# Two operands of a gather-attention kernel's matmuls, held over 128 partitions or over the 20 or 28 that carry data

## The chip, the cores and the metric

The kernel runs on one core of a Trainium2 chip. The metric is the time of one execution on the device, in microseconds (us); lower is better. "PE" is TensorE's matmul, "PEld" its weight load, DVE is VectorE, ACT ScalarE, POOL GpSimd, SP SyncE.

## What is computed

The reference runs four layers over 6250 nodes of 256 features, each added to its input after a layer norm: a graph adapter, a dense mixture of 6 experts, two rounds of graph attention (GAT) with one head, and a mixture of 4 experts whose router is itself a graph attention with 4 heads. The change lies in the attention, which is run three times. For one round it is:

```python
def _gat_conv(h, W_l, al, ar, b, src, dst, n):
    hp = h @ W_l
    el = hp @ al
    er = hp @ ar
    e = leaky_relu(el[src] + er[dst], 0.2)
    emax = segment_max(e, dst, num_segments=n)
    ex = exp(e - emax[dst])
    denom = segment_sum(ex, dst, num_segments=n)
    alpha = ex / denom[dst]
    return segment_sum(hp[src] * alpha[:, None], dst, num_segments=n) + b
```

There are 106,250 edges in the two one-head rounds and 131,072 in the router's.

## The kernel before

The edges are sorted by destination ahead of the attention, so that each *group* of edges belongs to one block of 128 nodes. A group is K x 128 edges: K = 2 in the one-head rounds (464 groups each) and K = 4 in the router's (304 groups). `attention` is one program for both, with a software pipeline written out by hand: `pipeline(engine, NG, parts, RING)` emits for each engine, group after group, its parts with an offset each, and semaphores order the engines.

For one group:

- POOL gathers K x 128 rows of a table in DRAM into `G` (L782), one indirect DMA for 128 edges, up to RING groups ahead (16 or 8).
- ACT writes each edge's node number as bits beside the gathered scores (`node_bits`, L911 and L912).
- PE turns scores and bits from edges on partitions to edges on columns (`turn_scores`, L802), into `pA`, which has ROWS partitions: 20 in the one-head rounds (4 for the scores and 16 bits), 28 in the router's (12 and 16). ACT copies it to `aT` in SBUF (`copies`, L901).
- PE multiplies `aT` by `sel` (`spread`): one matmul of 256 columns in a one-head round (L812), and in the router's one of 512 columns into `pT` (L816) and four into `pW` (L820). The result has, for each node of the block and each edge, the score, or a very low number if the edge is not that node's.
- DVE takes the maximum over the edges (`mt`, L1045 or L1072), then the running maximum and the factors; ACT and DVE make the weights; PE sums weighted rows into `pU` (L856 or L859); DVE adds them to `acc` (L1169 or L1156).

`sel` is a constant of the round. Both `sel` and `aT` are allocated with 128 partitions. Partitions 0 to ROWS-1 hold data; DVE sets the whole of both to zero ahead of the first group, and as only the first ROWS partitions are written afterwards, the others stay zero. The matmuls take all 128:

```python
sel, selT = sb("sel", [P, SPREADS, P], BF16), sb("selT", [P, SPREADS, ROWS], BF16)
aT = sb("aT", [P, 2, K * P], BF16)
...
c(v.memset(sel[:, :, :], 0.0))
c(v.memset(aT[:, :, :], 0.0))
```

`c(...)` is a `Chain`: each of its instructions adds one to `s_set`, and DVE waits for it before the next. PE and ACT wait for `s_set` to reach NSET before the first group.

In the router's round PE has further work that depends on none of this: `dense_product` computes parts of the last experts in f32 (two matmuls of 512 columns or four of 256 a group, each recorded as two), from group 8 to group 295 (L876 for the hidden layer, L881 for the output). In every group PE runs, in this order, `lookup` (L840), `sums` (L859), `dense_product`, `spread` (L816, L820), `turn_scores` (L802).

Another stage is referred to below, the graph adapter (`adapter`): for each 4 blocks of nodes PE runs four transposes (L1371, 128 rows), then `pA` (L1375, contraction over 128 rows, result of 64), `pB` (L1379, 128 rows), and `pO` (L1384, contraction over 64 rows).

Of the kernel before, what the change touches and what calls it, by code (L numbers as in the profile page):

```python
# [15 lines left out]
ACT = mybir.ActivationFunctionType  # L16
AX = mybir.AxisListType
F32 = mybir.dt.float32
BF16 = mybir.dt.bfloat16
# [4 lines left out]
P = 128  # L24
# [18 lines left out]
K = 4  # L43
# [583 lines left out]
def g_ge(g, n):  # L627

    return not isinstance(g, int) or g >= n
# [29 lines left out]
def attention(self, gi, H, F, table, acc, m, adst, dense=None):  # L659
# [7 lines left out]
    v = nc.vector  # L667
    one = H == 1
    NG, K = NGS[gi], KS[gi]
# [6 lines left out]
    ROWS = BIT0 + BITS  # L676
    SP0 = R - BIT0 // 2
    grp = self.grp[gi]
    ctx, sb, ps, sem = self.scope()
    with ctx:  # L680
# [1 line left out]
        pay = sb("pay", [P, 2 * PART, K, PW], I32)  # L682
        G = sb("G", [P, RING, K, RW])
        SPREADS = H if one else H + 1
        sel, selT = sb("sel", [P, SPREADS, P], BF16), sb("selT", [P, SPREADS, ROWS], BF16)
        bit = sb("bit", [P, 1], I32)
        rowf, rowb = sb("rowf", [P, 1]), sb("rowb", [P, BITS])
        rown = sb("rown", [P, 1], I32)
        aT = sb("aT", [P, 2, K * P], BF16)
        t1, t2, t3, mn = (sb(x, [P, H]) for x in ("t1", "t2", "t3", "mn"))  # L690
        dm, alpha = sb("dm", [P, RING, H]), sb("alpha", [P, RING, H])
        if one:
# [4 lines left out]
        else:  # L697
# [4 lines left out]
            z, zl, d, p = (sb(x, [P, 2, K, H]) for x in ("z", "zl", "d", "p"))  # L702
# [5 lines left out]
        if one:  # L708
            pW = [ps(f"pW{b}", [P, 512]) for b in range(2)]
            pA, pP = [ps(f"pA{b}", [ROWS, K * P], BF16) for b in range(2)], [ps(f"pP{b}", [P, 512]) for b in range(2)]  # L710
            pU = [ps(f"pU{b}", [P, 512]) for b in range(2)]
        else:
            pW = ps("pW", [P, H, K * P])
            pA, pT, pLU = [ps("pA", [ROWS, (H + 1) * P], BF16)], ps("pT", [P, K * P]), ps("pLU", [P, 512])
# [18 lines left out]
        s_bits, s_sel = sem("s_bits"), sem("s_sel")  # L733
# [4 lines left out]
                sem(x) for x in ("s_ST", "s_L", "s_z", "s_d", "s_p", "s_split", "s_S", "s_rhs", "s_au", "s_near",  # L738
                                 "s_Lcopied"))
        block = ctx.enter_context(nc.Block())  # L740
        NSET = 35 if one else 39

        @block.sync
        def _(sp):
# [42 lines left out]
        def _(pe):  # L787
# [4 lines left out]
            pe.wait_ge(s_sel, 3)  # L792
            pe.wait_ge(s_set, NSET)

# [96 lines left out]
        def _(act):  # L891
            a = nc.scalar
            act.wait_ge(s_sel, 2)
            a.activation(sel[0:ROWS, :, :].rearrange("r h p -> r (h p)"), pA[0][:, 0:SPREADS * P], ACT.Copy).then_inc(s_sel, 1)
            act.wait_ge(s_set, NSET)

            def copies(g, j, turn):
                act.wait_ge(s_A, g + 1)
                if g_ge(g, 2):
                    act.wait_ge(s_W, g - 1)  # L900
                a.activation(aT[0:ROWS, j % 2, :], pA[j % len(pA)][:, 0:K * P], ACT.Copy).then_inc(s_aT, 1)  # L901

            def node_bits(g, j, turn):

# [94 lines left out]
            if one:  # L999
                pipeline(act, NG, [(0, score), (0, rescale), (2, copies), (3, node_bits), (-2, copy_weights), (0, weights)], RING)  # L1000
            else:
                pipeline(act, NG, [(0, dense_drain), (1, near), (2, copies), (0, rescale), (-1, weights), (0, dense_gelu),
                                   (1, distances), (3, node_bits)], RING)

        @block.vector
        def _(dve):
            c = Chain(dve, s_set)
            c(v.tensor_copy(rown[:, :], self.rowid[:, :]))
            c(v.memset(selT[:, :, :], 0.0))
            c(v.memset(rowb[:, :], 0.0))  # L1010
            c(v.memset(sel[:, :, :], 0.0))
            c(v.memset(aT[:, :, :], 0.0))
            for n in range(7):
                c(v.tensor_scalar(bit[:, 0:1], rown[:, :], n, 1, ALU.logical_shift_right, ALU.bitwise_and))
                c(v.tensor_copy(rowf[:, :], bit[:, 0:1]))
# [10 lines left out]
            if not one:  # L1026
# [4 lines left out]
                v.memset(tabs[:, :, :, :, :], 0.0)  # L1031
            assert c.n == NSET, c.n
            group_block = [dve.alloc_register(f"block_{self.uid}_{j}") for j in range(RING)]
# [1257 lines left out]
```

## Time and profile before

| | us |
|---|---|
| median of 3 runs | 8177.62 |
| lowest, highest | 8170.98, 8179.65 |
| the profiled execution's own time | 8179.65 |
| its span in the profile | 8177.9 |
| one-head round, first layer | from about 3446 to 4650 of the span |
| one-head round, second layer | from about 4830 to 5990 |
| router's round | from 6357 to about 7950 |

The profile is one execution. A row of the windows view gives, for a stretch of the span, how long each engine was busy (and how many instructions it ran), the mean granted clock of TensorE as a share of full speed, the busy share of the DMA engines, and GB/s. The granted clock is at any time one of two levels, 1.2 GHz (0.50) or 2.4 GHz (1.00); a value between is a mean over the stretch.

### The profile page before, as it was taken

To read this page: it belongs to the slowest core of one execution; us is meant where nothing else is said; L and a number is where in the kernel's file an instruction comes from. 1 tells how busy PE (TensorE), PEld (TensorE's weight loads), DVE (VectorE), ACT (ScalarE), POOL (GpSimd) and SP (SyncE) were. 2 spreads that over 40 slices of the span, in tenths; PEclk is the share of its full clock that TensorE was granted. 3 is DMA by queue.
4 is the path that set the end of the run, shared out by engine and by line. 5 is a ranking of instruction groups with operands and counts; after the bars stand their busy time and mean duration, and the time that the engine had idled before them with its cause. 6 is when DMAs were issued, how large, how long until landed. Compare 5 with 4: busy or idle time off the path is not lost. (4 is left out here: it accounts for less than half of the span.)

```text
span 8177.9 us, 116177 instructions
## 1 busy us (share of the span) xinstructions
PE 4396.1 (54%) x22490; PEld 2786.9 (34%) x22610; DVE 5392.1 (66%) x18777; ACT 3584.6 (44%) x11436; POOL 5852.7 (72%) x6709
## 2 busy tenths in 40 slices
PE   0000008915269992466666656666612677777768
PEld 0000007912135551344444434444411344444435
DVE  9999308913112221577777767777741899999987
ACT  0000003401012220277777547777721688888872
POOL 2777777777777777777777777777777777777750
PEclk9999999956589996699999979999966799999989
DMA  5111111200010000134434323444310211111113
GB/s 160 26 25 26 24 22 42 47 2 3 2 29 1 1 1 1 51 107 108 108 108 108 84 74 107 108 108 108 107 29 5 41 28 27 28 27 28 28 32 117
DMA packets 476255, 426.34 MB, mean 52 GB/s; under 512 B 269726, under 2 KB 409876, under 8 KB 475668
## 3 DMA queue, kind: packets, MB, share of 16 engines
q0 software_dynamic: 214016, 282.62, 15.0%
q1 hardware_dynamic: 224020, 120.13, 5.4%
q10 hardware_dynamic: 37632, 17.48, 0.9%
q14 instruction: 428, 3.51, 0.1%
q8 instruction: 159, 2.61, 0.1%
HBM read 341.50 MB, written 78.72 MB: 51 GB/s over the span
## 5 line engine op out<-in xcount | busy, mean ns | idle before, releaser
L438 POOL DMA_INDIRECT pay_sorted<-pay,pos x1856 | 1857.5, 1001 | 667.6 <-issue 291.9
L782 POOL DMA_INDIRECT G<-tab_gat,pay x1856 | 1788.9, 964 | 591.4 <-issue 559.0
L782 POOL DMA_INDIRECT G<-tab_rt,pay x1216 | 1154.4, 949 | 427.5 <-issue 298.0
L275 POOL DMA_INDIRECT attr_sorted<-rows,pos x832 | 841.4, 1011 | 389.2 <-issue 253.1
L856 PE MATMUL pU<-G,PM 128*128 128x257 f32 x3712 | 994.0, 391 | 2.5 <-DVE acc L1169 2.4
L802 PE MATMUL pA<-identb,G 128*20 128x128 bf16 (+1 forms) x3072 | 388.5, 226 | 943.8 <-DMA G<-tab_gat,pay 810.6
L901 ACT ACTIVATE aT<-pA 20x256 bf16<-20x256 bf16 (+1 forms) x1232 | 519.2, 421 | 527.3 <-PE pA L802 517.8
L1072 DVE TENSOR_REDUCE mt<-pW 128x4 f32<-128x2048 f32 x304 | 694.5, 2285 | 14.3 <-PE pW L820 12.9
L856 PEld LDWEIGHTS pU<-G,PM 128*128 128x128 f32 x3712 | 652.6, 196 | 59.0 <-ACT PM L953 3.0
L802 PEld LDWEIGHTS pA<-identb,G 128*20 128x20 bf16 (+1 forms) x3072 | 163.9, 92 | 1451.7 <-DMA G<-tab_gat,pay 1196.7
L323 ACT ACTIVATE rows<-lo 128x16 f32<-128x16 f32 x52 | 11.6, 229 | 1138.4 <-DMA attr_sorted<-rows,pos 1078.8
L947 ACT ACTIVATE e<-pW,adst 128x256 f32<-128x256 f32 x928 | 431.2, 465 | 172.9 <-DVE mt L1045 127.0
L1045 DVE TENSOR_REDUCE mt<-pW 128x1 f32<-128x256 f32 x928 | 390.7, 421 | 124.8 <-PE pW L812 116.9
L1673 DVE TENSOR_TENSOR t<-pO,BL 128x1024 f32<-128x1024 f32 (+1 forms) x78 | 90.7, 1163 | 573.7 <-PE pO L1620 573.6
L1657 ACT ACTIVATE H<-pH,B 128x512 f32<-128x512 f32 (+1 forms) x312 | 206.5, 662 | 593.0 <-PE pH L1609 592.1
L1169 DVE SCALAR_TENSOR_TENSOR acc<-acc,alpha,pU 128x257 f32 x928 | 442.6, 477 | 25.9 <-issue 17.4
L962 ACT ACTIVATE PT<-e,bias 128x256 f32<-128x256 f32 x928 | 456.5, 492 | 0.7 <-DVE e L1161 0.7
L1161 DVE SCALAR_TENSOR_TENSOR e<-e 128x256 f32<-128x256 f32 x928 | 397.7, 429 | 36.9 <-ACT e L947 2.9
L928 ACT ACTIVATE Nm<-iota,pay 128x128 bf16<-128x128 f32 x1216 | 383.2, 385 | 0.0
L828 PE MATMUL pP<-ident,PT 128*128 128x128 f32 x1856 | 364.3, 279 | 0.0
L336 PE MATMUL turned<-ident,gsum 128*1 128x128 f32 x24 | 5.6, 411 | 632.7 <-DVE gsum L406 632.7
L953 ACT ACTIVATE PM<-pP 128x256 f32<-128x256 f32 x928 | 332.0, 358 | 8.5 <-PE pP L828 7.8
(327 smaller groups left out, 11639.2 us busy)
## 6 DMA issues: line engine op xcount, KB each, us to landing
pay_sorted<-pay,pos POOLq DMA_INDIRECT x1856, 2.1
G<-tab_gat,pay POOLq DMA_INDIRECT x1856
G<-tab_rt,pay POOLq DMA_INDIRECT x1216, 2.4
expert_parts<-pos SPq DMA_DIRECT2D x144, 128.0 KB, 1.7
yl<-expert_parts SPq DMA_DIRECT2D x36, 512.0 KB, 3.8
attr_sorted<-zattr SPq DMA_DIRECT2D x1, 16896.0 KB, 53.4
rows<-attr_sorted ACTq DMA_DIRECT2D x256, 66.0 KB
attr_sorted<-rows,pos POOLq DMA_INDIRECT x832, 2.2
```

Source lines behind the costliest of these rows:

```text
L275: pool.indirect_dma_start(out=self.attr_sorted, out_offset=bass.IndirectOffsetOnAxis(ap=pos0[:, t:t + 1], axis=0), in_=rows[:, j, k, :], i ...
L438: pool.indirect_dma_start(out=out, out_offset=bass.IndirectOffsetOnAxis(ap=self.pos[g][:, lo + n:lo + n + 1], axis=0), in_=self.pay[g][:, ...
L782: pool.indirect_dma_start(out=G[:, j, k, 0:R], out_offset=None, in_=table, in_offset=bass.IndirectOffsetOnAxis(ap=pay[:, g % (2 * PART), k ...
L802: ins = nc.tensor.transpose(pA[j % len(pA)][:, k * P:(k + 1) * P], parts[:, k, 0:ROWS], self.identb[:, :])
L856: ins = nc.tensor.matmul(u[:, 0:F], PM[:, j % 2, k * P:(k + 1) * P], G[:, j, k, 0:F], start=(k == 0), stop=(k == K - 1))
L901: a.activation(aT[0:ROWS, j % 2, :], pA[j % len(pA)][:, 0:K * P], ACT.Copy).then_inc(s_aT, 1)
L947: a.activation(e[:, j % 2, :], pW[j % 2][:, 0:K * P], ACT.Identity, bias=ad).then_inc(s_y, 1)
L962: a.activation(PT[:, s, :], e[:, s, :], ACT.Exp, bias=bias[:, j % 4:j % 4 + 1]).then_inc(s_PT, 1)
L1045: v.tensor_reduce(mt, pW[s][:, 0:K * P], AX.X, ALU.max).then_inc(s_max, 1)
L1072: v.tensor_reduce(mt, pW[:, :, :], AX.X, ALU.max).then_inc(s_max, 1)
L1161: v.scalar_tensor_tensor(e[:, j % 2, :], e[:, j % 2, :], SLOPE, e[:, j % 2, :], ALU.mult, ALU.max).then_inc(s_e, 1)
L1169: v.scalar_tensor_tensor(ac, ac, alpha[:, j, 0:1], pU[j % 2][:, 0:F], ALU.mult, ALU.add).then_inc(s_acc, 1)
```

## The change

`sel` and `aT` are allocated with ROWS partitions in place of 128, so the three matmuls that read them (L812, L816, L820) contract over 20 or 28 rows. The two memsets that made the other partitions zero are gone, and NSET is two less. The copies into both tiles write what they wrote before.

```diff
@@ attention
-        sel, selT = sb("sel", [P, SPREADS, P], BF16), sb("selT", [P, SPREADS, ROWS], BF16)
+        sel, selT = sb("sel", [ROWS, SPREADS, P], BF16), sb("selT", [P, SPREADS, ROWS], BF16)
@@
-        aT = sb("aT", [P, 2, K * P], BF16)
+        aT = sb("aT", [ROWS, 2, K * P], BF16)
@@
-        NSET = 35 if one else 39
+        NSET = 33 if one else 37
@@ scalar
-            a.activation(sel[0:ROWS, :, :].rearrange("r h p -> r (h p)"), pA[0][:, 0:SPREADS * P], ACT.Copy).then_inc(s_sel, 1)
+            a.activation(sel[:, :, :].rearrange("r h p -> r (h p)"), pA[0][:, 0:SPREADS * P], ACT.Copy).then_inc(s_sel, 1)
@@ copies
-                a.activation(aT[0:ROWS, j % 2, :], pA[j % len(pA)][:, 0:K * P], ACT.Copy).then_inc(s_aT, 1)
+                a.activation(aT[:, j % 2, :], pA[j % len(pA)][:, 0:K * P], ACT.Copy).then_inc(s_aT, 1)
@@ vector
-            c(v.memset(sel[:, :, :], 0.0))
-            c(v.memset(aT[:, :, :], 0.0))
```

## Rows read from the trace of the kernel before

**Rows 1.** The page, part 1: busy us of each engine, share of the span, instructions
```profile
PE 4396.1 (54%) x22490; PEld 2786.9 (34%) x22610; DVE 5392.1 (66%) x18777; ACT 3584.6 (44%) x11436; POOL 5852.7 (72%) x6709
```

**Rows 2.** Windows: first one-head round, second, the router's round
```profile
core 0: us, PE busy (x) PEld busy (x) DVE busy (x) ACT busy (x) POOL busy (x), PEclk, DMA share, GB/s
3440.00:4710.00 1270.00, 809.11 (x4340) 526.61 (x4341) 991.64 (x3936) 872.03 (x3270) 951.94 (x1000) 0.95 0.38 103
...
4900.00:6000.00 1100.00, 693.58 (x3873) 447.00 (x3872) 869.52 (x3445) 791.96 (x2998) 825.51 (x859) 0.99 0.39 106
...
6355.00:7950.00 1595.00, 1153.02 (x6765) 631.25 (x6885) 1484.95 (x6419) 1274.61 (x3740) 1154.36 (x1216) 0.94 0.17 29
```

**Rows 3.** Waits in the first one-head round: total us, times, longest
```profile
PEld pA L802 <- DMA G<-tab_gat,pay: 588.6, 428, 3.1
...
POOL G L782 <- issue: 277.5, 911, 0.3
```

**Rows 4.** Windows of 40 us in the first one-head round
```profile
3480.00:3520.00 40.00, 27.91 (x144) 18.00 (x144) 30.76 (x122) 28.42 (x109) 30.47 (x32) 0.91 0.38 104
4080.00:4120.00 40.00, 24.88 (x142) 15.84 (x141) 32.45 (x130) 29.68 (x112) 30.39 (x32) 1.00 0.39 105
```

**Rows 5.** Waits in the router's round
```profile
PEld pLU L840 <- DVE dm L1139: 290.5, 194, 2.2
...
POOL G L782 <- PE pLU L859: 118.0, 239, 2.1
...
DVE mt L1072 <- PE pW L820: 12.9, 18, 7.1
```

**Rows 6.** Lines of PE in the router's round, from 6410 to 7925
```profile
L881 PE MATMUL pE<-W,pay 128*128 128x256 f32 x1152 | 300.6, 407 | 0.0
L820 PE MATMUL pW<-aT,sel 128*128 128x512 bf16 x1110 | 297.9, 390 | 7.9 <-DVE mt L1072 4.1 <-DVE L L1116 0.4 <-issue 0.2
L876 PE MATMUL pE<-XT,W 128*128 128x512 f32 x576 | 296.4, 639 | 0.0
...
L816 PE MATMUL pT<-aT,sel 128*128 128x512 bf16 x232 | 92.0, 396 | 0.0
```

**Rows 7.** Windows of 40 us in the router's round
```profile
6370.00:6410.00 40.00, 28.35 (x122) 10.13 (x125) 34.83 (x138) 26.97 (x88) 30.25 (x33) 0.50 0.23 36
6410.00:6450.00 40.00, 31.30 (x155) 14.17 (x156) 35.76 (x158) 30.80 (x87) 30.25 (x33) 0.86 0.14 17
...
6890.00:6930.00 40.00, 28.49 (x177) 16.22 (x181) 37.63 (x159) 32.67 (x98) 29.32 (x32) 1.00 0.17 30
...
6970.00:7010.00 40.00, 31.33 (x171) 16.87 (x172) 37.09 (x166) 31.81 (x96) 29.33 (x31) 0.91 0.18 31
...
7250.00:7290.00 40.00, 31.67 (x160) 15.99 (x162) 35.26 (x151) 30.23 (x87) 27.12 (x30) 0.83 0.16 25
```

**Rows 8.** Timeline of PE in the adapter, one chunk
```profile
1993.53 1.11 PE L1371 MATMUL pN<-ident,nt 128*128 128x128 f32 x4 [3.23 <-DVE nt L1338]
1994.58 3.37 PE L1375 MATMUL pA<-XT,wd 128*64 x4
...
2000.71 3.59 PE L1384 MATMUL pO<-wu,fu 64*128 64x256 f32 x8 [0.85 <-ACT fu L1400]
```

**Rows 9.** Windows of PE alone: the adapter's chunks, then the same chunk
```profile
1890.00:2040.00 150.00, 95.06 (x198) 0.65 0.02 2
...
1994.00:1996.00 2.00, 2.00 (x6) 0.50 0.03 2
1996.00:1998.00 2.00, 1.95 (x3) 0.62 0.02 1
1998.00:2000.00 2.00, 1.04 (x2) 1.00 0.02 1
...
2002.00:2004.00 2.00, 2.00 (x6) 0.50 0.02 1
```

**Rows 10.** Setup: the memset of aT (ns), and PE's first scores
```profile
L1012 DVE MEMSET aT<- x3: 272/272/485, 3447.0 to 6358.3; 128x256 uint32 x2, 128x512 uint32 x1
...
6370.20 0.58 PE L802 MATMUL pA<-identb,G 128*28 128x128 bf16 x4 [4.55 <-DMA G<-tab_rt,pay]
```

## The prediction, on record before the changed kernel ran

> **What bounds the kernel now.** I began with the page's part 1 [rows 1]: no engine is busy for more than 72% of the span, so the kernel has stages with different limits and the question is what sets the pace where the changed matmuls run. The windows by stage [rows 2] give the three attention rounds. Then the waits of each say which engine waits for which.
>
> In a one-head round POOL sets the pace. PE's first work in a group, the weight load of `turn_scores`, waited 588.6 us in all for the gather's DMA [rows 3]. POOL itself waited for nothing that another engine does: its idle time stands as "issue", 0.3 us between gathers, 911 times. In a window of 40 us POOL ran 32 gathers of 0.95 us: 30.4 us, and 32 x 0.3 us = 9.6 us of issue, which is all of the 40 [rows 4]. A group has two gathers, so its period is 2.5 us, whatever PE does as long as it takes less.
>
> In the router's round DVE sets the pace: 1484.95 us busy of 1595, 93% [rows 2]. PE waited 290.5 us for DVE (the lookup table, behind `dm`), which is about 1 us in each of 304 groups; DVE waited 12.9 us for `pW`, 18 times [rows 5], and up to 7.1 us of it is the wait for the first group. POOL waits for a free slot of `G`, 118.0 us. So PE has some 1 us to spare in a group here, and 1153 / 304 = 3.8 us of work, in a period of 1595 / 304 = 5.2 us.
>
> The third thing to read is the granted clock, since PE's spare time hangs on it: 0.95 and 0.99 in the one-head rounds, 0.94 in the router's [rows 2]. It is not steady: single windows of 40 us have 0.91, 0.86 or 0.83 among others of 1.00 [rows 4, 7]. The stage is thus one where the clock already falls now and then, and comes back.
>
> **The two memsets.** The memset of `aT` takes 272 ns in a one-head round and 485 ns in the router's [rows 10]; that of `sel` is smaller (a quarter and five eighths of the elements). Together under 0.6 us and under 1.1 us, each with its place in a chain of DVE instructions; under 2.5 us over the three rounds with the waits between them. In the one-head rounds POOL's gathers start beside the setup and set the pace from then on, 16 groups ahead; a shorter setup is then waited out at the next gather. In the router's, PE's first `turn_scores` at 6370.2 waited for the DMA of `G` for 4.55 us [rows 10], so the setup was over before. Cost 0; if that cover were gone, a gain of 1 us in that round. The shorter chain's NSET changes no order.
>
> **Duration of the three matmuls and their loads.** No row shows a bf16 matmul of 20 or 28 rows. The nearest is `pO` of the adapter, 64 rows and 256 columns in f32: 8 records in 3.59 us, 0.45 us each at the low clock [rows 8], where records of L881, 128 rows and the same 256 columns, have a mean of 407 ns over a stretch at mostly the full clock [rows 6]. Columns set the time, and nothing there is shorter for having fewer rows. So: 0 from below. From the other side, if `pW` came out shorter, the gain would be what DVE waits for it, at most 12.9 us in the router's round [rows 5] and nothing in the others, where the DMA sets the pace.
>
> **The clock.** This is the edit's one large effect, I think. The adapter shows 64-row matmuls at work [rows 8, 9]. In one chunk PE runs transposes and `pA`, contractions over 128 rows, for 4.4 us without a gap from 1993.53, and the clock, at 0.50 until 1996, rises within the next window and is at 1.00 from 1998 to 2000. Then `pO`, with 64 rows, keeps PE busy from 2000.71 to 2004.30, 3.6 us without a gap; the clock is back at 0.50 and stays there: PE busy 2.00 us of 2.00 and clock 0.50 from 2002 to 2004. The result of `pA` has only 64 columns of the array and did raise it, so it is the rows that tell. Over the adapter PE was busy 95.06 us of 150 and had 0.65 [rows 9], while the one-head rounds with 24.88 us of 40 had 1.00 [rows 4]: the same share of busy time. I read this as: a matmul over fewer rows does less to keep the clock up, for the same busy time. The zeros on partitions 28 to 127 counted as work.
>
> The Trainium skill ("TensorE: Matmul & The Clock Gate", Part 1) says that a block watches how busy PE is, and that activity releases the clock. Taken as busy time alone it would leave this kernel at its time, since busy time is unchanged; that is my first rival below, and the rows of the adapter speak against it.
>
> How far does the clock fall? In the router's round `pW` and `pT` are 297.9 + 92.0 = 390 us of PE's 1153 [rows 2, 6], 34% of its work, and go from 128 rows to 28. The dense matmuls, 300.6 + 296.4 us, stay. When PE had the score matmuls without the dense ones, at 6370 to 6410, the clock was 0.50 even with 28.35 us of 40 busy [rows 7]: the dense ones hold it up, and the score matmuls help. The bounds are no change, 0.94, and the adapter's 0.65. I move by the share of work that changes: 0.94 - 0.34 x (0.94 - 0.65) = 0.84, an estimate.
>
> What does that cost? The pace of this round is read from DVE's busy time in 40 us, as DVE's work for a group is fixed: 37.63 at clock 1.00, 37.09 at 0.91, 35.76 at 0.86, 35.26 at 0.83 [rows 7]. That is 1.4%, 5.0% and 6.3% less for 0.09, 0.14 and 0.17 of clock: between 0.16% and 0.37% for each 0.01. Short low stretches fit in PE's spare 1 us a group, longer ones don't, hence the rise. From 0.94 to 0.84 it is 1.6% to 3.7% of the 1515 us with dense work: 24 to 56 us. I take the middle, 40 us: the low stretches will be more frequent first, not longer.
>
> In the one-head rounds the changed matmul is one of 256 columns in each period of 2.5 us, against five of 512 in 5.2 us in the router's, so a smaller part of PE's work loses rows. I take 0.91 as an estimate, the clock that the window from 3480 has, where POOL ran 32 gathers as it did at 1.00 [rows 4]. Cost 0; the work that hides it is the gathers. Were a whole round at the low clock, PE's 24.88 us of 40 would become about 50 and PE would set the pace; I see nothing that brings it there, since a fall doubles PE's busy share, which brings the clock back.
>
> **The sum.** 8179.65 + 40 = 8220 for the profiled execution's own time (span 8177.9 and 1.75 around it). It is 2 us above the median of the runs shown, so against the median: 8218 us, 0.5% slower.
>
> **Rivals.**
> - No change. Either the clock goes by busy time, or it falls as forecast and PE's spare 1 us takes it all. For it: windows at 0.91 lose only 1.4%, and at the lower price and a clock of 0.90 the loss is 0.6% of 1515 us, 10 us. Against it: the adapter's 64-row rows. Time 8165 to 8194; chance 0.26.
> - Much slower. The clock drops to the adapter's 0.65 in the router's round, low stretches join, and PE becomes the bound: 0.29 of clock at 0.37% for each 0.01 is 10.7% of 1515 us, 162 us, so 8340 us. For it: with fewer rows a fall is harder to undo. It decides once a group's PE work exceeds DVE's 5.2 us, that is, once low stretches last over more than a group. Chance 0.12.
> - Faster. The matmul with a quarter of the rows ends sooner, `pW` is ready sooner, and DVE's 12.9 us of waits in the router's round go, with 1 us of setup: 8164 us. It needs a clock that doesn't fall and a duration for which no row speaks; it decides from 16 us on, which the waits hardly allow. Chance 0.05.
>
> The forecast itself, slower by 0.2% to 1.2%, has 0.57. Its own range is 8195 to 8275. A measurement of this kernel tells about 0.2%, 16 us, from no change. Range for 8 in 10: from 8170 (no change) to 8320 (most of the way to the much slower case). Faster 0.05, same 0.26, slower 0.69.
>
> **What the profile after would show.** Right: `pW` and `pT` with 28 rows and the same durations at the same clock; the router's round at a mean clock near 0.84, 40 us longer; the one-head rounds at about 0.91 and as long as before, POOL still at 32 gathers in 40 us; DVE's waits for `pW` up from 12.9 us to tens; the memsets gone and the first gathers' times unmoved. Wrong: an unchanged clock (then rows don't count, or too little), or a fallen clock and an unchanged round (then the spare time is larger than I read). A one-head round that got longer would mean that PE, not POOL, came to set its pace.

## The result: 2.3% slower

The changed kernel took 8376.8 us (8360.0 to 8391.0, 4 runs) against 8177.8 us (8171.0 to 8179.7, 4 runs) of the kernel before: ratio 1.0235, 95% interval 1.0212 to 1.0257. The prediction was 8218 us, within 8170 to 8320. The sign and the cause were as forecast; the loss was 199 us, five times the 40 us forecast.

The profiled execution of the changed kernel has a span of 8381.4 us, 203.5 more than before. Windows of its three rounds, each from the first to the last maximum on DVE (in the router's round, those of the groups with dense work), with the busy times of PE, PEld, DVE, ACT and POOL, then the granted clock:

```profile
3452.00:4623.00 1171.00, 888.36 (x4147) 530.30 (x4148) 928.22 (x3699) 866.26 (x3237) 885.73 (x922) 0.89 0.40 107
4803.00:5976.00 1173.00, 890.01 (x4153) 532.57 (x4152) 926.21 (x3701) 860.41 (x3237) 886.13 (x923) 0.89 0.40 107
6403.00:8107.00 1704.00, 1541.58 (x6598) 733.16 (x6599) 1420.50 (x6029) 1228.14 (x3552) 1091.43 (x1154) 0.69 0.14 24
```

The same stretches of the kernel before:

```profile
3456.00:4630.00 1174.00, 759.14 (x4151) 487.77 (x4151) 931.94 (x3701) 854.84 (x3237) 888.70 (x922) 0.97 0.40 107
4811.00:5985.00 1174.00, 746.56 (x4151) 480.05 (x4151) 930.97 (x3700) 853.29 (x3234) 888.67 (x922) 0.98 0.40 107
6412.00:7904.00 1492.00, 1096.82 (x6484) 609.04 (x6597) 1397.44 (x6028) 1218.63 (x3556) 1094.98 (x1154) 0.97 0.16 27
```

The one-head rounds kept their length while their clock fell from 0.97 and 0.98 to 0.89. All of the loss is in the router's round: 1704 us against 1492, 212 us, at a clock of 0.69 against 0.97. PE is busy for 445 us more there (somewhat less in truth, as the trace of before lacks some records of matmuls: 6484 beside 6597 weight loads); DVE's busy time is the same within 2%. DVE's own account closes: in this stretch it waited 168.9 us for `pW` against 5.8 before and 36.8 us for ACT's `p` against 12.2, and was busy for 23 us more, 211 us in all.

Windows of 40 us in that round of the changed kernel (those of before are in [rows 7]):

```profile
6480.00:6520.00 40.00, 40.00 (x138) 18.21 (x138) 29.59 (x122) 23.18 (x68) 21.97 (x25) 0.50 0.14 24
6520.00:6560.00 40.00, 33.93 (x170) 16.80 (x169) 35.66 (x156) 31.73 (x98) 27.45 (x30) 0.84 0.17 26
...
6640.00:6680.00 40.00, 40.00 (x140) 17.89 (x138) 30.46 (x131) 26.97 (x75) 22.87 (x25) 0.51 0.13 20
...
6840.00:6880.00 40.00, 38.92 (x135) 17.92 (x136) 29.68 (x125) 25.10 (x79) 21.97 (x25) 0.50 0.15 23
6880.00:6920.00 40.00, 40.00 (x138) 18.02 (x136) 29.66 (x123) 26.58 (x74) 22.25 (x24) 0.50 0.12 20
```

This is what the prediction did not expect. Of the 43 windows from 6400 to 8120, seven have PE busy for 40.00 us of 40, at a clock of 0.50 or 0.51. The low stretches are not only more frequent: some are long, and in them PE has no idle time at all, yet the clock does not come back. By the trace's clock, 25 low stretches of the 69 here last over 10 us, the longest 99 us, and they make 888 of the 1041 us at the low level; in the kernel before one of 25 lasts over 10 us, the first, and all make 104 us. DVE runs 29.6 us of 40 there, 21% less than its 37.63 at the full clock.

The timeline of PE inside such a stretch (start, duration, instructions):

```profile
6886.27 0.60 PE L816 MATMUL pT<-aT,sel 28*128 28x512 bf16 x1
6886.67 1.91 PE L820 MATMUL pW<-aT,sel 28*128 28x512 bf16 x4
6888.51 0.61 PE L802 MATMUL pA<-identb,G 128*28 128x128 bf16 x4
6889.05 0.28 PE L840 MATMUL pLU<-tabs,pay 128*128 128x24 bf16 x4
6889.18 0.36 PE L859 MATMUL pLU<-pfs,pay 128*128 128x60 bf16 x4
6889.36 3.76 PE L881 MATMUL pE<-W,pay 128*128 128x256 f32 x8
6893.05 0.60 PE L816 MATMUL pT<-aT,sel 28*128 28x512 bf16 x1
```

A group takes 6893.05 - 6886.27 = 6.78 us, with each matmul behind the last: PE at 1.2 GHz sets the pace. DVE in the same stretch waits for `pW`, which it hardly did in steady state before (its `mt` is L1072 there and L1070 here, as two lines are gone):

```profile
6881.84 2.29 DVE L1070 TENSOR_REDUCE mt<-pW 128x4 f32<-128x2048 f32 x1 [1.53 <-PE pW L820]
...
6888.62 2.29 DVE L1070 TENSOR_REDUCE mt<-pW 128x4 f32<-128x2048 f32 x1 [1.22 <-PE pW L820]
```

The waits of the round (total us, times, longest) say the same; before, these two were 12.9 and 118.0 us [rows 5]:

```profile
POOL G L782 <- PE pLU L859: 344.5, 271, 2.6
...
DVE mt L1070 <- PE pW L820: 177.7, 148, 8.3
```

The matmuls themselves did not get slower at a given clock. Loads and matmuls of `pW` and matmuls of `pT` (ns, least, median, most), changed kernel and then before:

```profile
L820 PEld LDWEIGHTS pW<-aT,sel x1216: 90/94/147, 6362.4 to 8146.0; 28*128 28x128 bf16 x174
L820 PE MATMUL pW<-aT,sel x1216: 374/374/629, 6362.8 to 8146.4; 28*128 28x512 bf16 x174
...
L812 PE MATMUL pW<-aT,sel x928: 277/278/391, 3451.6 to 5974.2; 20*128 20x256 bf16 x186
...
L816 PE MATMUL pT<-aT,sel x304: 384/385/604, 6362.4 to 8143.6; 28*128 28x512 bf16 x152
```
```profile
L820 PEld LDWEIGHTS pW<-aT,sel x1216: 95/98/152, 6371.5 to 7942.8; 128*128 128x128 bf16 x174
L820 PE MATMUL pW<-aT,sel x1158: 379/379/634, 6371.9 to 7943.2; 128*128 128x512 bf16 x193
...
L812 PE MATMUL pW<-aT,sel x928: 271/283/396, 3455.5 to 5983.6; 128*128 128x256 bf16 x186
...
L816 PE MATMUL pT<-aT,sel x242: 377/379/634, 6375.8 to 7940.4; 128*128 128x512 bf16 x121
```

With 28 or 20 rows the loads and matmuls of `pW` are some 5 ns shorter at the median, and the matmul of `pT` is 6 ns longer. The Trainium skill ("TensorE: Matmul & The Clock Gate", "Why this matters for your kernels", the row on small-K matmuls) says that a single matmul with K = 32 takes as long as one with K = 128; the trace agrees within 6 ns.

### The profile page after: what moved, and what is told of

Its sections match the earlier page's. It is cut to its first block and busy times, and to the rows that moved or that the text cites. A ratio compares the mean times of both kernels' runs of the same rounds, so it can differ in the third digit from the quotient of the medians.

```text
span 8381.4 us, 116291 instructions
## 1 busy us (share of the span) xinstructions
PE 5109.7 (61%) x22610; PEld 3003.6 (36%) x22610; DVE 5402.5 (64%) x18771; ACT 3613.6 (43%) x11436; POOL 5838.5 (70%) x6709
## 5 line engine op out<-in xcount | busy, mean ns | idle before, releaser
L856 PE MATMUL pU<-G,PM 128*128 128x257 f32 x3712 | 1087.8, 420 | 2.2 <-DVE acc L1167 2.2
L802 PE MATMUL pA<-identb,G 128*20 128x128 bf16 (+1 forms) x3072 | 432.1, 248 | 630.6 <-DMA G<-tab_gat,pay 537.9
L1070 DVE TENSOR_REDUCE mt<-pW 128x4 f32<-128x2048 f32 x304 | 695.5, 2288 | 178.4 <-PE pW L820 177.7
L856 PEld LDWEIGHTS pU<-G,PM 128*128 128x128 f32 x3712 | 714.2, 214 | 72.2 <-ACT PM L953 2.4
L802 PEld LDWEIGHTS pA<-identb,G 128*20 128x20 bf16 (+1 forms) x3072 | 180.9, 98 | 1215.0 <-DMA G<-tab_gat,pay 867.1
L828 PE MATMUL pP<-ident,PT 128*128 128x128 f32 x1856 | 447.0, 326 | 0.0
L876 PE MATMUL pE<-XT,W 128*128 128x512 f32 x576 | 445.8, 918 | 0.0
L820 PE MATMUL pW<-aT,sel 28*128 28x512 bf16 x1216 | 431.9, 489 | 12.7 <-DVE mt L1070 12.7
L881 PE MATMUL pE<-W,pay 128*128 128x256 f32 x1152 | 425.1, 533 | 0.0
```

The source lines that it names most:

```text
L802: ins = nc.tensor.transpose(pA[j % len(pA)][:, k * P:(k + 1) * P], parts[:, k, 0:ROWS], self.identb[:, :])
L828: ins = nc.tensor.transpose(pP[j % 2][:, k * P:(k + 1) * P], PT[:, j % 2, k * P:(k + 1) * P], self.ident[:, :])
L856: ins = nc.tensor.matmul(u[:, 0:F], PM[:, j % 2, k * P:(k + 1) * P], G[:, j, k, 0:F], start=(k == 0), stop=(k == K - 1))
L876: ins = nc.tensor.matmul(pE[:, :], W1[:, x, k, i * P:(i + 1) * P], XT[:, k, c * CB * P:(c + 1) * CB * P], start=(k == 0), stop=(k == KT - 1))
L1070: v.tensor_reduce(mt, pW[:, :, :], AX.X, ALU.max).then_inc(s_max, 1)
```

## The experiments

All times are medians; ratios are to the kernel before, run on the same chip, with the 95% interval. "Dense stretch" is the router's round from the maximum of group 8 to that of group 295, in the run's profile, which is one execution. `ROWS` is 20 or 28. The theory: a matmul counts for the granted clock by its rows; fewer full-row matmuls let it fall; and the loss is what PE at 1.2 GHz no longer gets done in DVE's 5.2 us a group. The rivals: the tiles' allocation or the memsets; busy time alone; a cost of few-row matmuls or of switching between them and full ones.

**Only the matmuls' rows.** Tiles and memsets as before, operands cut in the three matmuls:

```diff
-nc.tensor.matmul(pW[:, h, :], sel[:, h, :], aT[:, j % 2, :], ...)
+nc.tensor.matmul(pW[:, h, :], sel[0:ROWS, h, :], aT[0:ROWS, j % 2, :], ...)
```

> The kernel before with its full tiles and both memsets; only the three matmuls read partitions 0 to ROWS-1. If the number of rows in the matmuls is the cause, the time is that of the changed kernel, 8360 to 8390 us, with a clock near 0.68 in the router's round. If the tiles' allocation or the missing memsets had a part in it, the time lies clearly below, towards 8178.

8359.0 us, ratio 1.0227 (1.0210 to 1.0244): the changed kernel's 1.0235 within the intervals. Its dense stretch was 1658 us at clock 0.73 in the profile of its fastest execution, 8337.6 us. The rows of the matmuls are the cause; allocation and memsets have no part that shows.

**In the router's round alone, and in the one-head rounds alone.** The same cut in L816 and L820, or in L812.

> Few rows in the router's round alone (28 rows in pT and pW), 128 in the one-head rounds. If all of the loss lies where DVE and PE set the pace: about 8377 us, and the one-head rounds back at a clock of 0.95 and more. If the one-head rounds lose too and something else gave it back: below 8340 us.

> Few rows in the one-head rounds alone (20 rows), 128 in the router's. Clock falls there to about 0.89 as in the changed kernel, POOL keeps its pace of 2.5 us a group: 8178 us within 0.2%. If a lower clock costs time there as well: over 8195 us.

Router's round alone: 8369.9 us, 1.0236 (1.0219 to 1.0253), all of the loss; its dense stretch was 1683 us at 0.70. One-head rounds alone: 8166.6 us, 0.9982 (0.9970 to 0.9995), so not a loss but a gain of 0.2% or less. The first round of this second kernel:

```profile
3456.00:4626.00 1170.00, 895.67 (x4153) 534.52 (x4152) 932.71 (x3700) 860.42 (x3238) 883.51 (x923) 0.89 0.40 108
```

The clock is 0.89 as in the changed kernel, PE's busy time 137 us more than before, and the round is no longer for it (it is 4 us shorter), as POOL is the bound.

**How many rows.** Both tiles with 64 or 96 partitions, zeros from ROWS on:

```diff
-aT = sb("aT", [P, 2, K * P], BF16)
+aT = sb("aT", [64, 2, K * P], BF16)
```

> Both tiles with 64 partitions, zeros from ROWS on. If a matmul counts for the clock by its rows, the router's round lies between: clock 0.75 to 0.90, time 8200 to 8330 us. If what matters is only whether the array is full, or a switch between full and partial matmuls: as the changed kernel, 8360 us or more. If only busy time counts: 8178 us.

> Both tiles with 96 partitions. By rows: between 64 rows (8253 us) and 128 (8176 us), 8180 to 8225 us, clock in the router's round over that of 64 rows. By a full array or not: as 64 rows or slower.

64 rows: 8253.3 us, 1.0097 (1.0080 to 1.0114). 96 rows: 8203.4 us, 1.0024 (1.0007 to 1.0040). Dense stretches, 64 and then 96:

```profile
6399.00:7980.00 1581.00, 1323.68 (x6608) 625.82 (x6608) 1406.80 (x6029) 1216.69 (x3553) 1094.13 (x1154) 0.82 0.15 26
```
```profile
6405.00:7935.00 1530.00, 1195.02 (x6595) 633.93 (x6595) 1401.36 (x6029) 1219.57 (x3552) 1094.21 (x1155) 0.90 0.16 27
```

Rows 28, 64, 96, 128 give clocks 0.69, 0.82, 0.90, 0.97 and stretches of 1704, 1581, 1530, 1492 us. In this round it is graded, not a matter of a full array or not; and busy time alone is out, as PE is busier the lower the clock. The one-head rounds are less plain: there 96 rows had 0.91 and 0.90 and 64 rows 0.92 and 0.91, hardly more than the 0.89 of 20 rows, against 0.97 and 0.98 with 128. So the fall does not follow the number of rows in one proportion everywhere, and why is open. With 64 rows the low stretches of the router's round were more frequent and not longer: 129 of them, four over 10 us.

**Values in the spare rows.** The spare partitions of `aT` hold 1.0; those of `sel` stay 0, so the sums are the same.

```diff
-c(v.memset(aT[:, :, :], 0.0))
+c(v.memset(aT[:, :, :], 1.0))
```

> 128 rows, but the spare partitions of aT hold 1.0 in place of 0 (those of sel stay 0, so the sums are the same). If rows count whatever their values: 8176 us within 0.3%. If values that toggle count: a clock closer to 1.00, at most 10 us faster.

8179.0 us, 0.9999 (0.9984 to 1.0014); dense stretch 1492 us at 0.97. Zeros in all spare rows count for as much as ones moving past zero weights.

**Half of the dense work.** One of two matmuls of the hidden layer and two of four of the output are left out, so the stored parts of the experts lack half of their sums; with 28 rows and with 128.

```diff
-for k in range(KT):
+for k in range(KT // 2):
...
-for k in range(HID // P):
+for k in range(HID // P // 2):
```

> The changed kernel with half of the dense matmuls left out (one of two of the hidden layer, two of four of the output; the experts' parts that it stores are then incomplete). The clock in the router's round is as low as in the changed kernel or lower, 0.50 to 0.70. If the price of the clock is that PE's work at 1.2 GHz exceeds DVE's 5.2 us a group, PE now has room and the time returns to that of the next kernel within 0.4%. If few-row matmuls cost time by themselves (a drain at each switch, a later pW): over 1% slower than it.

> The kernel before with the same half of the dense matmuls left out, 128 rows. Clock in the router's round below the 0.94 of before, as less full-row work is left. Time 8150 to 8190 us: DVE sets the pace.

28 rows: 8231.5 us, 1.0060 (1.0043 to 1.0076). 128 rows: 8171.4 us, 0.9997 (0.9983 to 1.0010). Dense stretches, 28 and then 128 rows:

```profile
6403.00:7955.00 1552.00, 1476.09 (x5739) 592.51 (x5739) 1407.31 (x6029) 1209.51 (x3552) 1089.61 (x1155) 0.50 0.16 26
```
```profile
6411.00:7896.00 1485.00, 1045.41 (x5647) 488.21 (x5742) 1397.46 (x6028) 1229.32 (x3557) 1094.05 (x1154) 0.84 0.16 27
```

With 28 rows the clock never rose in 1552 us, and still the loss fell from 199 us to 60 (8231.5 - 8171.4). So the price of the clock hangs on how much PE has to do. But I had expected the loss to go to within 0.4%, and it is 0.7%. The stretch has 288 groups, so a group took 1552 / 288 = 5.39 us against 1485 / 288 = 5.16 with 128 rows. PE was busy for 5.13 us of each at 1.2 GHz: half the dense work gives it next to no room. DVE's waits in this stretch are for ACT's `p`, 68.1 us in 36 waits, and no longer for `pW`. Whether any of those 60 us would be left with PE well under DVE's pace was not tried.

**One of five, four of five.** 28 rows in `pT` alone, or in `pW` alone; 128 in all else.

> 128 rows everywhere but in pT of the router's round, one of its five score matmuls, which gets 28. By rows: a fifth of the fall in full-row work, clock above that of 96 rows or near it, 8178 to 8215 us. If any switch between matmuls of few rows and of 128 costs time or clock: near the changed kernel, over 8300 us.

> 28 rows in the four matmuls of pW alone, 128 in pT and in the one-head rounds. By rows: most of the loss, 8290 to 8365 us. By a switch: as many switches as with pT alone, so the same time as that kernel.

`pT`: 8189.0 us, 1.0020 (1.0001 to 1.0040), clock 0.97 and 1501 us in the dense stretch. `pW`: 8290.5 us, 1.0147 (1.0129 to 1.0165), 0.81 and 1589 us. Each has the same number of switches between few-row and full matmuls, one run of few-row matmuls a group; the loss of the second is some seven times the first's. A cost of switching is at most the whole of the first's 0.2%, 0.4% at the end of its interval. The two add up to 1.7%, and both together cost 2.4%: the loss grows faster than the rows that go.

**The changed kernel with more work.** Ahead of `pT` in each group of the router's round, two bf16 matmuls of 128 rows that nothing uses:

```diff
+for _ in range(2):
+    nc.tensor.matmul(pT[:, :].rearrange("p (k c) -> p k c", k=K), self.identb[:, :],
+                     self.identb[:, :].unsqueeze(1).to_broadcast([P, K, P]), start=True, stop=True)
 nc.tensor.matmul(pT[:, :], sel[:, H, :], aT[:, j % 2, :], ...)
```

> The changed kernel with more work: ahead of pT in each group of the router's round, PE runs two bf16 matmuls of 128 rows and 512 columns (identity times identity) into pT, which the real one overwrites. If low clock for want of full-row work is the cause, the added work of 0.43 us a group at the full clock makes it faster: clock over 0.75, 8220 to 8340 us. If few-row matmuls cost time by themselves, or PE's busy time is the limit at any clock: 8377 us or more, up to 8600.

8249.8 us, 1.0092 (1.0075 to 1.0109): 127 us faster than the changed kernel, by doing more. The dense stretch, and the line of the added matmuls:

```profile
6396.00:7971.00 1575.00, 1357.77 (x7167) 670.00 (x7165) 1402.65 (x6027) 1231.96 (x3549) 1093.91 (x1153) 0.90 0.15 26
```
```profile
L817 PE MATMUL pT<-identb 128*128 128x512 bf16 x608 | 207.9, 428 | 3.0 <-ACT aT L904 3.0
```

608 matmuls more, and PE's busy time falls from 1541.58 to 1357.77 us, since the clock is 0.90 in place of 0.69. This is the strongest evidence that full-row work is what was lacking. It also shows that the clock is not all: at the same 0.90, 96 rows took 1530 us and this 1575. PE's added work stands ahead of `pW`, and DVE waited 55.8 us for `pW` here against 17.0 with 96 rows.

**A try at a faster kernel.** 20 rows in the one-head rounds, and in the router's round `pT` computed twice, with 128 rows:

```diff
+nc.tensor.matmul(pT[:, :], sel[:, H, :], aT[:, j % 2, :], start=True, stop=True)
 nc.tensor.matmul(pT[:, :], sel[:, H, :], aT[:, j % 2, :], start=True, stop=True).then_inc(s_near, 1)
```

> A try at a faster kernel: 20 rows in the one-head rounds (as the run with few rows there alone, 0.2% faster), 128 in the router's, and pT computed twice there, so that more full-row work keeps the clock up. If the last low stretches of before cost time: clock over 0.97 in the router's round, 8145 to 8165 us. If pT's 0.21 us more ahead of pW costs as much as it gives: 8167 us or more.

8173.9 us, 0.9994 (0.9985 to 1.0004): no gain over before that shows. Against 20 rows in the one-head rounds alone its ratio is 0.1% higher, but the two intervals overlap. The dense stretch has clock 0.98, as that kernel had without the second `pT`, and 1496 us against 1488. The only version whose interval lies below the kernel before is thus the one with few rows in the one-head rounds alone, by 0.05% to 0.3%.

## Why the prediction was wrong in size

- *POOL paces the one-head rounds, and a lower clock costs nothing there.* Right: clock 0.89 (0.91 forecast), rounds of 1171 and 1173 us against 1174 each.
- *Memsets at 0.* Right: with and without them the ratio is the same (1.0227 and 1.0235).
- *The matmuls' durations don't change.* Right to 6 ns.
- *Fewer rows do less to keep the clock up, and zeros count as work.* Right, shown by the number of rows, by the ones and by the added full-row matmuls. But the rows of the adapter, from which I drew it, did not show it, and in that I was lucky. The row between those in [rows 9] is

```profile
2000.00:2002.00 2.00, 1.29 (x4) 0.73 0.03 2
```

  With two levels, a mean of 0.73 puts the fall at about 2000.9, 0.2 us after `pO` began and behind two pauses of PE of 0.86 and 0.85 us, so `pO` did not bring it about. Nor is it telling that the clock stayed down: `pO` ran on for 3.4 us, while the 128-row work took 4.0 us, from 1993.53 to about 1997.5, until the clock rose. "So it is the rows that tell" did not follow.
- *Busy time alone, the first rival.* I had drawn it from the Trainium skill ("TensorE: Matmul & The Clock Gate", Part 1). It is out: PE was busy 1541.58 us of 1704 at 0.69, and 1096.82 of 1492 at 0.97.
- *How far the clock falls: 0.84.* Wrong, the first step that failed: 0.68 to 0.69 in the changed kernel, 0.70 and 0.73 in the two others with 28 rows. I moved from 0.94 towards the adapter's 0.65 by the share of work that lost rows. That treats each low stretch as one that ends by itself. They did not: low stretches lasted for up to 99 us. My reading of why is an inference that no run isolates: once the clock is low, a group's full-row work is spread over 6.78 us instead of 5.2, so that there is less of it in a given time just when more is needed. The adapter's 0.65, my lower bound, was no like case, as PE stops there between chunks for over 3 us [rows 8].
- *What 0.01 of clock costs: 0.16% to 0.37%, taken at its middle.* Wrong by the same cause, the second step that failed: (1704 - 1492) / 1492 = 14.2% for 0.28 of clock is 0.51% for each 0.01 (0.46% and 0.47% in the two other kernels with 28 rows). At 96 rows it was 2.5% for 0.07 (0.36%), at 64 rows 6.0% for 0.15 (0.40%). The rows I took the price from had short low stretches, part of which PE's spare 1 us a group absorbs; a long one has the full price, 6.78 us against 5.2 for every group. "More frequent first, not longer" is the sentence that failed; it held with 64 rows.

The two errors multiply: 0.28 of clock in the stretch with dense work (0.26 over the whole round) in place of 0.10, at 0.51% in place of 0.26%, so that the term of 40 us for the router's round measured 212 us in the profiles. The rival "much slower", which had a chance of 0.12, is what happened, and even its 162 us and 8340 us were short. It had named the point from which it decides, PE's work in a low stretch over DVE's 5.2 us; with 3.8 us of work a group at a clock of 0.94, which I estimate at 7 us at 1.2 GHz, I could have seen from [rows 2] that any low stretch over a group long passes it.

## What to carry to other kernels

From this kernel I take the following. Before cutting the contraction of a matmul to the rows with data, ask what else keeps TensorE's clock up and whether PE at half clock would still fit into the pace of its stage; if it would not, leave the zeros in, since here they cost no time that shows (379 ns against 374) and helped to hold the clock. Where another engine sets the pace even then, as POOL in the one-head rounds, fewer rows are harmless. To price a fall of the clock, don't extend a line through short falls: compute the group's period at the low level, and ask whether the stage can leave it.

## What the runs showed that I had not expected

- A busy PE did not bring the clock back: PE busy for 40.00 us of 40 and 0.50 or 0.51 in seven windows of 43, and 0.50 through all of the 1552 us with half of the dense work. What ends a low stretch no run shows.
- The POOL gathers of the one-head rounds were a few ns shorter with few rows: 961 and 959 ns at the mean with 20 rows (changed kernel, few rows in the one-head rounds alone), 959 and 961 with 64 and 96, and 962 to 965 in five kernels with 128 rows there. Over 1856 gathers 4 ns is 7 us, which fits the 0.2% gain. Why is open. One further profiled execution with 128 rows, that with ones in the spare rows, had 978 ns and a second round of 1203 us; its kernel's median was unmoved.
